# Softmax sums of the second cross attention: elementwise adds on DVE over a group, one product with ones per group, three probability buffers

### Which function is being tuned?

```python
# x: (2, 128, 512), ctx_1024: (2, 2048, 512), 16 heads of 32
x = x + _L1_xattn_ref(_layernorm(x, axis=-1), ctx_1024, ctx_1024, ...)

def _L1_xattn_ref(q, k, v, Wq, bq, Wk, bk, Wv, bv, Wo, bo):
    def proj(x, W, b):
        y = x @ W + b
        return y.reshape(B, -1, H, Dk).transpose(0, 2, 1, 3)
    qh = proj(q, Wq, bq)
    kh = proj(k, Wk, bk)
    vh = proj(v, Wv, bv)
    scores = jnp.einsum('bhqd,bhkd->bhqk', qh, kh) / jnp.sqrt(jnp.float32(Dk))
    weights = jax.nn.softmax(scores, axis=-1)
    x = jnp.einsum('bhqk,bhkd->bhqd', weights, vh)
    x = x.transpose(0, 2, 1, 3).reshape(B, S, D_MODEL)
    return x @ Wo + bo
```

### What was edited?

The probabilities of a group's four units are added up elementwise on DVE into a new tile `acc` (three adds of 128x2048 per group); only the sum is multiplied with ones, once per group, after the outputs of the next group's first unit. `pr` has three buffers; the exponentials of unit u wait for the outputs of unit u-3 and for the add that read it. The first add of a group waits for the product with ones of the group before. `mz`, `inv` and `of` move into the tile `normed`, which is free in this stage. On DVE, a group's adds stand before its division, and the division waits for the product of the sums.

```diff
--- before.py
+++ after.py
@@ -1525,19 +1525,21 @@
         v = sb("v", [P, S // P, D])
         ct_hi = sb("ct_hi", [P, 2, KC, W], F32R)
         ct_lo = sb("ct_lo", [P, 2, KC, W], F32R)
-        pr = sb("pr", [P, 2, HG, D])
+        pr = sb("pr", [P, 3, HG, D])
+        acc = sb("acc", [P, HG, D])
         mx = sb("mx", [P, G, HG, BLOCKS])
-        mz = sb("mz", [P, G, P])
+        mz = c.a[:, 0, :].rearrange("p (g t) -> p g t", g=G)
         mt = sb("mt", [P, G, P], F32R)
         row = sb("row", [P, P], F32R)
         ones = sb("ones", [P, 32])
-        inv = sb("inv", [P, 2, P])
-        of = sb("of", [P, 2, P])
+        inv = c.a[:, 1, 0:2 * P].rearrange("p (u t) -> p u t", u=2)
+        of = c.a[:, 1, 2 * P:4 * P].rearrange("p (u t) -> p u t", u=2)
         consts = sem("consts")
         t_ready, ct_hi_ready, ct_lo_ready = sem("t_ready"), sem("ct_hi_ready"), sem("ct_lo_ready")
         k_ready, k_out, v_ready, v_out = sem("k_ready"), sem("k_out"), sem("v_ready"), sem("v_out")
         m_ready, m_read, mz_ready, mz_turned, mt_ready = sem("m_ready"), sem("m_read"), sem("mz_ready"), sem("mz_turned"), sem("mt_ready")
         s_ready, p_ready, av_done = sem("s_ready"), sem("p_ready"), sem("av_done")
+        added, summed = sem("added"), sem("summed")
         inv_ready, of_ready, hi_ready, lo_ready = sem("inv_ready"), sem("of_ready"), sem("hi_ready"), sem("lo_ready")
 
         def bank(u, h):
@@ -1549,6 +1551,10 @@
 
         def tokens(b):
             return slice(b * P, (b + 1) * P)
+
+        def adds(u):
+
+            return (U - 1) * (u // U) + max(1, u % U)
 
         def keys_of(n):
             return slice(W * (n % BLOCKS), W * (n % BLOCKS) + W)
@@ -1565,7 +1571,7 @@
 
             @block.gpsimd
             def _(pool):
-                pool.memset(mz[:], 0.0).then_inc(consts, 1)
+                pool.memset(mz, 0.0).then_inc(consts, 1)
                 pool.memset(ones[:], 1.0).then_inc(consts, 1)
                 c.pool_chain.step(pool.memset(row[:].bitcast(F32), 0.0))
                 for h in range(HG):
@@ -1596,11 +1602,12 @@
                         act.copy(v[:, NB * (n % BLOCKS) + j, :], c.psum[:, BV + j, :]).then_inc(v_out, 1)
 
                 def exps(u):
-                    if u >= 2:
-                        act.wait_ge(av_done, u - 1)
+                    if u >= 3:
+                        act.wait_ge(av_done, u - 2)
+                        act.wait_ge(added, adds(u - 3))
                     act.wait_ge(s_ready, u + 1)
                     for h in range(HG):
-                        act.activation(pr[:, u % 2, h, :], c.psum[:, bank(u, h), :], ACT.Exp, scale=SCALE).then_inc(p_ready, 1)
+                        act.activation(pr[:, u % 3, h, :], c.psum[:, bank(u, h), :], ACT.Exp, scale=SCALE).then_inc(p_ready, 1)
 
                 def high(b, g):
                     act.wait_ge(of_ready, G * b + g + 1)
@@ -1645,11 +1652,23 @@
                     dve.wait_ge(m_read, 2 * HG * BLOCKS * (b + 1))
                     if b >= 1:
                         dve.wait_ge(mz_turned, b)
-                    dve.tensor_reduce(mz[:].rearrange("p g (h r) -> p (g h) r", r=32)[:, :, 0],
+                    dve.tensor_reduce(mz.rearrange("p g (h r) -> p (g h) r", r=32)[:, :, 0],
                                       mx[:].rearrange("p g h n -> p (g h) n"), AX.X, ALU.max, negate=True).then_inc(mz_ready, 1)
 
+                def add(b, g):
+
+                    for i in range(1, U):
+                        u = UNITS * b + U * g + i
+                        dve.wait_ge(p_ready, HG * u + HG)
+                        if i == 1 and u > U:
+                            dve.wait_ge(summed, G * b + g)
+                        if i > 1:
+                            dve.wait_ge(added, adds(u - 1))
+                        other = pr[:, (u - 1) % 3] if i == 1 else acc[:]
+                        dve.tensor_tensor(acc[:], pr[:, u % 3], other, ALU.add).then_inc(added, 1)
+
                 def divide(b, g):
-                    dve.wait_ge(av_done, UNITS * b + U * (g + 1))
+                    dve.wait_ge(summed, G * b + g + 1)
                     dve.reciprocal(inv[:, g % 2, :], c.psum[:, SUMS + g % 2, P:2 * P]).then_inc(inv_ready, 1)
                     dve.wait_ge(inv_ready, G * b + g + 1)
                     dve.tensor_tensor(of[:, g % 2, :], c.psum[:, SUMS + g % 2, 0:P], inv[:, g % 2, :], ALU.mult).then_inc(of_ready, 1)
@@ -1672,9 +1691,11 @@
                             turned(n + 1)
                         maxima(n, 1)
                     maximum(b)
-                    for g in range(G - 1):
-                        divide(b, g)
-                        low(b, g)
+                    for g in range(G):
+                        add(b, g)
+                        if g < G - 1:
+                            divide(b, g)
+                            low(b, g)
                     if b < B - 1:
                         turned(BLOCKS * (b + 1))
                     else:
@@ -1780,12 +1801,18 @@
                     for k in range(4):
                         first, last = i == k == 0, i == U - 1 and k == 3
                         for h in range(HG):
-                            pe.matmul(c.psum[rows(h), into, 0:P], v[:, 4 * i + k, g * P + 32 * h:g * P + 32 * h + 32],
-                                      pr[:, u % 2, h, P * k:P * k + P], start=first, stop=last, skip_group_check=True)
+                            mm = pe.matmul(c.psum[rows(h), into, 0:P], v[:, 4 * i + k, g * P + 32 * h:g * P + 32 * h + 32],
+                                      pr[:, u % 3, h, P * k:P * k + P], start=first, stop=last, skip_group_check=True)
+                    mm.then_inc(av_done, 1)
+
+                def sums(b, g):
+
+                    pe.wait_ge(added, (U - 1) * (G * b + g + 1))
+                    for k in range(4):
                         for h in range(HG):
-                            mm = pe.matmul(c.psum[rows(h), into, P:2 * P], ones[:], pr[:, u % 2, h, P * k:P * k + P],
-                                           start=False, stop=last, skip_group_check=True)
-                    mm.then_inc(av_done, 1)
+                            mm = pe.matmul(c.psum[rows(h), SUMS + g % 2, P:2 * P], ones[:], acc[:, h, P * k:P * k + P],
+                                           start=False, stop=k == 3, skip_group_check=True)
+                    mm.then_inc(summed, 1)
 
                 pe.wait_ge(consts, 2 + HG)
                 turn(0)
@@ -1803,9 +1830,12 @@
                         scores(u)
                         if u > UNITS * b:
                             outputs(u - 1)
+                        if u % U == 1 and u % UNITS > U:
+                            sums(b, u % UNITS // U - 1)
                     if b < B - 1:
                         turn(BLOCKS * (b + 1))
                     outputs(UNITS * (b + 1) - 1)
+                    sums(b, G - 1)
 
 
 def linear_attention_1(c):
```

### What does the profiler show before the change?

How to read it: one execution, slowest core, us unless ns; L and a number is a source line. 1 busy time by engine, 2 the same in 40 slices (tenths; PEclk the granted TensorE clock), 3 DMA queues, 4 the chain that set the end, 5 groups by cost and what they waited for, 6 DMA issues and landing times. The chain is left out here.

```text
span 2081.1 us, 38825 instructions
## 1 busy us (share of the span) xinstructions
PE 1862.0 (89%) x16548; PEld 1640.0 (79%) x16548; DVE 1265.3 (61%) x1581; ACT 907.6 (44%) x1340; POOL 250.2 (12%) x132
## 2 busy tenths in 40 slices
PE   4999999999857977999986999999699898889897
PEld 4889888898755757898985888888699886777775
DVE  5666667666657755788783341341369546677775
ACT  3434333343326333545542226325333434576674
POOL 0222232222210001222220000000200000000011
PEclk9999999999977987999997999999899999799998
DMA  5200000000032332544443100100145303577763
GB/s 207 94 19 22 12 22 14 19 21 2 1 127 80 122 122 103 182 167 176 174 170 107 40 23 6 39 21 3 67 166 186 116 19 125 183 282 261 283 243 131
DMA packets 38664, 216.37 MB, mean 104 GB/s; under 512 B 5344, under 2 KB 5600, under 8 KB 14832
## 3 DMA queue, kind: packets, MB, share of 16 engines
q1 hardware_dynamic: 37360, 205.76, 27.8%
q0 software_dynamic: 1152, 8.39, 1.0%
HBM read 213.61 MB, written 0.52 MB: 103 GB/s over the span
## 5 line engine op out<-in xcount | busy, mean ns | idle before, releaser
L149 DVE TENSOR_TENSOR w_lo<-raw,w_hi 128x2048 fp32r<-128x2048 f32 x132 | 301.3, 2290 | 137.0 <-ACT w_hi L141 131.5
L141 ACT CAST w_hi<-raw 128x2048 fp32r<-128x2048 f32 x130 | 246.7, 1908 | 239.6 <-PE psum L164 147.6
L162 PE MATMUL psum<-xt_hi,w_hi 128*128 128x256 f32 x976 | 284.9, 292 | 31.8 <-DVE w_lo L149 19.6
L163 PE MATMUL psum<-xt_lo,w_hi 128*128 128x256 f32 x976 | 280.8, 288 | 0.0
L164 PE MATMUL psum<-xt_hi,w_lo 128*128 128x256 f32 x976 | 280.5, 287 | 0.0
L162 PEld LDWEIGHTS psum<-xt_hi,w_hi 128*128 128x128 f32 x976 | 191.8, 197 | 38.9 <-issue 22.0
L163 PEld LDWEIGHTS psum<-xt_lo,w_hi 128*128 128x128 f32 x976 | 192.0, 197 | 0.2
L164 PEld LDWEIGHTS psum<-xt_hi,w_lo 128*128 128x128 f32 x976 | 191.7, 196 | 0.0
L1641 DVE TENSOR_REDUCE at_mx<-psum 128x2 f32<-128x512 f32 x128 | 79.5, 685 | 135.4 <-PE psum L1727 135.4
L162 PE MATMUL psum<-x_ct_hi,x_wk_hi 128*128 128x256 f32 x512 | 148.3, 290 | 4.2 <-DVE x_ct_lo L629 4.2
L163 PE MATMUL psum<-x_ct_lo,x_wk_hi 128*128 128x256 f32 x512 | 144.7, 283 | 0.0
(11 more groups left out here) (329 smaller groups left out, 4451.8 us busy)
## 6 DMA issues: line engine op xcount, KB each, us to landing
raw<-in_weights SPq DMA_DIRECT2D x174, 1024.0 KB, 5.0
x_raw<-in_ctx SPq DMA_DIRECT2D x32, 512.0 KB, 3.7
a_bv<-in_a_bv SPq DMA_DIRECT2D x1, 2048.0 KB, 7.2
x_cos<-in_cos SPq DMA_DIRECT2D x1, 1024.0 KB, 6.6
x_sin<-in_sin SPq DMA_DIRECT2D x1, 1024.0 KB, 8.7
residual<-in_x SPq DMA_DIRECT2D x1, 512.0 KB, 3.7
x_bias<-in_x_bo SPq DMA_DIRECT2D x2, 256.0 KB, 7.9
a_bias<-in_a_bo SPq DMA_DIRECT2D x2, 256.0 KB, 6.8
```

The costliest lines, as they stand in the source:

```text
L141: act.copy(to, self.raw[:, first % RAW]).then_inc(self.hi_ready, 1)
L149: dve.tensor_tensor(to, self.raw[:, first % RAW], hi.bitcast(F32), ALU.subtract)\
L162: pe.matmul(out, lhs[0], rhs[0], start=first, stop=False)
L163: pe.matmul(out, lhs[0], rhs[1], start=False, stop=False)
```

### How fast was the old version?

| what | value |
|---|---|
| median of 3 runs | 2082.22 us (2079.36 to 2084.0) |
| the profiled execution: time, span | 2083.04 us, 2081.1 us |
| PE busy | 1862.0 us (89%) |
| DVE busy | 1265.3 us (61%) |
| ACT busy | 907.6 us (44%) |
| attention of batch 0, about | 1247 to 1300 us of the span |
| attention of batch 1, about | up to 1479 us of the span |
| 1247 to 1330 us (83 us): PE, ACT, DVE busy | 81.79, 44.15, 20.01 us |

### Did it help?

New time over old: 0.9955, so close to no change.

The changed kernel took 2073.28 us (median of 5 runs, 2072.68 to 2075.0) against 2083.41 us before (5 runs, 2079.36 to 2085.64). The ratio of the two kernels is 0.9955, 95% interval 0.9941 to 0.997, which is 9.4 us less; the two medians differ by 10.1 us. The kernel is faster. The forecast was 2075.6 us.

The account below looks back on a forecast made before the run. TensorE was taken to set the attention's pace at 3.2 us per unit. Each batch gains 4.8 us, less 1.8 or 1.2 us at its end: 3.0 + 3.6 = 6.6 us; 2082.2 - 6.6 = 2075.6 us, range 2071 to 2080.5.

Parts of the forecast that it names:

- the next limit: Attention units: an undisturbed unit costs 2.6 us, made of half an exponential block, the scores and two handovers.
- The full group: Four attention units with division and first add in ScalarE's way: 4 x 2.61 + 1.25 = 11.7 us instead of 12.8.
- The way to the fourteenth exponential block: Attention, each batch: 5.3 us gained less 0.5 us up to this block, so 4.8 us.
- the first five steps: Start of each attention batch: these unit-to-unit steps gain 3.0 us.
- two full groups: Inside each attention batch: two groups at 11.7 us instead of 12.8 gain 2.3 us.
- Adds of 2.29 us that fit: DVE, each group: 6.9 us of adds plus 1.6 us of division fit in over 10 us.
- The other side: DVE adds cost 3.4 us each, a group about 13.5 us, the kernel 2086 us; any slower result had chance 0.09.
- The loss at the end of a batch: Last group: turn, keys or last weight splits wait for DVE, giving back 1.8 us in batch 0, 1.2 in batch 1.

### Why was the prediction right, and what it mis-sized?

**The cause.** The kernel became 9.4 us faster by the ratio of the two kernels (0.9955; medians 2083.4 and 2073.3 us) because three quarters of the softmax-sum products with ones left TensorE, which set the pace of each attention unit. This is shown by itself: with those products left out of the kernel before and nothing added (no adds, two buffers, the old order; its divisor is then the sum over the last 512 keys alone), the kernel took 2070.3 us against 2084.05 us, and the stretch from the start of the attention to the end of the output projection fell from 240.6 to 229.2 us; in the changed kernel it is 233.3 us. The kernel before with only the third probability buffer and the new places of the small tiles showed no gain: 2085.2 us, ratio 0.9997 (0.9986 to 1.0008). The mean granted clock of the stretch was 0.99 in all of these, so another clock in this stretch is not the cause.

**What the next limit would be: right.** The prediction read the next limit from one place in the trace of before, where a unit had no output product ahead of it and came 2.61 us after the first instead of 3.2 (the two blocks from which it read the 3.2 us are 3.27 us apart, most others 3.21). After the change the units come 2.6 to 2.7 us apart (2.69 us in most steps), and ScalarE still waits 0.5 to 0.6 us for the scores in most of them. This is the loop of half an exponential block, then the scores, then the exponentials, and it is why the 18.5 us of TensorE busy time that went could not be gained in full.

**The full group: right as a sum.** A full group is the four units at whose start ScalarE is held by the division and the first add. Forecast 11.7 us, as four units of 2.61 us and 1.25 us for the product of the sums, the division, the rounding and the add in ScalarE's way; measured 11.57 us, as four units of 2.69 us and 0.81 us, against 12.8 before. The first unit's step took 0.73 us more than 2.69 us and the second's, behind the add, 0.08 us more, forecast 1 us and 0.25 us.

**The way to the fourteenth exponential block: right as a sum, partly by luck.** This block came 4.77 us sooner in batch 0 (36.42 us after the first instead of 41.19) and 4.60 us sooner in batch 1 (36.59 instead of 41.19), forecast 4.8. The forecast was 3.0 us from the first five steps and 2.3 us from two full groups, less 0.5 us for which no working is given. Measured in batch 0 were 2.23 us (13.28 instead of 15.51) and 2.54 us (23.14 instead of 25.68). The 3.0 us counted five steps of 3.2 us before, though the first of them already took 2.61 us.

**Adds of 2.29 us that fit: right.** The adds of 128x2048 in f32 took 2.29 us each. The other side, adds of 3.4 us after the mean of a similar add in an earlier layer (1691 ns for half the size), did not come true: it was priced from a mean, where that group's instructions range from 1.21 to 2.20 us with a median of 1.23. The Trainium skill, "VectorE: DVE Perf Modes", section "The TRN2 errata — SBUF-src ops pay a fixed extra latency per instruction", gives (N+151)/0.96 ns for such an add, 2291 ns at N = 2048; this trace agrees with 2284 to 2294 ns.

**The loss at the end of a batch: right in kind, over-sized.** The prediction took off 1.8 us for batch 0 and 1.2 us for batch 1 behind the fourteenth exponential block, because TensorE's next keys and the last division stand behind the third add of the last group. Measured from that block it was 1.15 us (12.15 instead of 11.00 us to the first key product) and 0.52 us (15.22 instead of 14.70 us to the last division). Two more units still gain there; from the last block alone the losses are 1.39 us (5.97 instead of 4.58) and 0.73 us (9.02 instead of 8.29). The third add ended 10.9 us after the fourteenth block, not 11.2. These two terms, 1.3 us too large together, are why the gain up to the output projection was 7.8 us and not 6.6. Of it 0.5 us was lost in the projection, which ran at a mean granted clock of 0.73 instead of 0.78 (7.7 against 7.3 us), so the stretch gained 7.3 us.

**What was not in the sum.** The prediction had no term for what lies behind this layer. It ran 2.9 us shorter in the profiled execution (591.3 us to the end against 594.2), with identical instructions. One piece is seen at the output projection of the linear attention: TensorE idled 3.95 us ahead of it in both kernels and came back to 2.4 GHz sooner in the changed one (mean granted clock over 10 us around the start 0.83 instead of 0.66). The removed work alone does not explain it: the changed kernel with two buffers, which has the same matmuls, took 595.7 us for this part, the kernel with the third buffer alone 594.3, the two without adds 591.8 and 591.3. These are single executions, and the spans of 13 executions of the kernel before range from 2078.2 to 2087.3 us, so 2.9 us can be the spread from one execution to the next. What decides it was not tested and stays open. Without this part the two spans differ by 6.8 us, against 6.6 us forecast; that this is so near is luck, since a gain of 7.8 us up to the projection met losses of 0.5 us in it and 0.5 us ahead of the stretch, which the prediction did not have.

**What the adds cost.** With the adds taken out of the changed kernel and its product left in place, the stretch took 229.8 us: 3.5 us less, of which 2.7 us at the two batch ends. Where the product stands costs 1.0 us up to the output projection. The third buffer, worth nothing alone, is what makes the adds affordable: with two buffers the changed kernel took 2109.8 us, 26 us more than before, since the exponentials then wait 2.67 us for an add in each group, which makes a full group 14.26 us long at full clock, and since TensorE's granted clock fell behind most of these waits (0.80 over 17 us behind the first in batch 0).

### What carries over to other kernels?

When work is taken from the engine that sets the pace, look in the trace of before for one place where that work happens to be missing, as the first step of a loop; its period is near the next limit (2.61 us read, 2.69 us measured), and the gain is the difference of the two periods and not the busy time removed. Work moved to an idle engine can be nearly free inside a loop, here about 0.4 us in the fifteen steps of a batch, and is paid at its ends, where other engines wait for its last piece, here 2.7 of 3.5 us. Count the buffers together with the new reader: a buffer that brings nothing alone can decide the sign of the change.

### What had not been expected of the hardware

Waiting cost TensorE more than the wait, but not each time. In the changed kernel with two buffers instead of three, weight loads idle for 3.5 us in all three groups of batch 0 that wait this long, and each time the lower of TensorE's two levels, 1.2 GHz, followed (0.29 us for four weight loads instead of 0.19, mean granted clock 0.80 over 17 us). In batch 1 the same 3.53 us were followed by full speed behind the first wait (granted clock 1.00, a group of 14.26 us); behind the second the weight loads began at full speed too, and the granted clock was at the lower level (0.50) from 1471 to 1473 us, some 2 us after TensorE had resumed (a group of 15.51 us). So the length of the wait alone does not decide whether the clock falls, and what does was not tested. In the changed kernel and in the one with the products only in every fourth unit, where such gaps are at most 1.9 us inside the attention, the mean granted clock of the stretch stayed at 0.99.

All that follows the changed layer, with identical instructions, took between 591.3 and 595.7 us in the six profiled executions; why is open.
